# Layer 1's grouped attention as one stream over query tiles, two batches side by side, on one Trainium2 core

## The chip, the cores and the metric

One core of a Trainium2 chip runs the whole program. The metric is the time of one execution in device microseconds; three runs of the kernel before have a median of 3176.02 us.

## The reference, cut to what matters

The program embeds a field and a text into x of shape (4, 576, 64) and runs four layers of attention and feed-forward over it. The change lies in layer 1's second part, whose attention has four query heads on two key heads of width 16, with a rotation of queries and keys by position and a causal mask:

```python
h = _rmsnorm(x, ln1_w)
q = (h @ wq.T).reshape(Bx, Tx, NH, HD).transpose(0, 2, 1, 3)      # NH = 4
k = (h @ wk.T).reshape(Bx, Tx, NKV, HD).transpose(0, 2, 1, 3)     # NKV = 2
v = (h @ wv.T).reshape(Bx, Tx, NKV, HD).transpose(0, 2, 1, 3)
q = q * cos + _rotate_half(q) * sin
k = k * cos + _rotate_half(k) * sin
scores = jnp.einsum('bhtd,bhsd->bhts', q, k) / jnp.sqrt(jnp.float32(HD))
scores = jnp.where(causal[None, None], scores, jnp.float32(-1e+30))
att = jax.nn.softmax(scores, axis=-1)
y = jnp.einsum('bhts,bhsd->bhtd', att, v).transpose(0, 2, 1, 3).reshape(Bx, Tx, Cx)
x = x + y @ wo.T
```

A part of experts follows, which the change leaves alone. Layer 0's second part has a grouped attention of the same kind, with 16 query maps on 4 key heads.

## The kernel before, in words

A batch has 576 tokens, in T = 6 tiles of Q = 96. Float32 products of scores are made from bfloat16 parts: each number is split into three parts, and six pairings of parts are laid side by side, so a head of width 16 becomes 96 rows.

**Layer 1's attention** (`layer1_ffn`, line 1659) runs in a loop of four passes, one per batch (line 2345), each closed by a small stage that clears semaphores on SyncE (`end_of_pass`, line 688). In a pass VectorE copies the normed input, sets constants, TensorE turns all six tiles (line 712) and projects them (line 1722), VectorE copies the result, rotates queries and keys (lines 1696 to 1702) and builds the split stacks (lines 333 to 346), TensorE turns the stacks (line 386), and VectorE and ScalarE copy them to `kT` and `qT` (line 367). Only then does the attention begin (`SplitAttention`, line 284). It needs the maximum of each row of scores first: TensorE computes the scores of a query tile head by head (line 411) and adds the mask by a further matmul with the identity (line 416); VectorE reduces them (line 537), splits the maxima into parts (lines 278 to 281), TensorE turns these (line 425), and ScalarE copies them below `qT` (line 498). Then the scores are computed a second time with keys in the rows (line 435), the maximum subtracted by the extra rows, ScalarE takes the exponential (line 508), and TensorE multiplies by v with a column of ones (line 449), the two key heads in two column groups of 32. The scores of tile t+1 are spread between the steps of tile t. A tile's outputs are copied, turned back (line 456) and divided by the row sums (lines 526, 528). After the last tile the outputs of all six are turned (line 712), multiplied by the output weights (line 726) and added to x (line 1710).

**Layer 0's attention** (`layer0_ffn`, line 765) is one stream over 24 tiles. A plan written out by hand gives each piece of work a slot: 84 slots per batch, one per step of turned scores (line 936), exponential (line 1008) and, every fourth slot, a product in four column groups (line 949). `SCORES_FROM` (line 787) says at which slot a tile's scores begin; projection, split, turns and maxima are placed around it. Each engine walks the slots in order and does what the plan holds for it. The projections are lines 88 to 90, the turns of the stacks line 898, those of the maxima line 924, scores and mask lines 913 and 916, the output's turn line 956, the reductions line 1093, and the repeats that GpSimd copies line 1058.

Both walk fixed orders, so a wait of one instruction holds up everything behind it on its engine.

## Time and profile before

| | |
|---|---|
| median of three runs | 3176.02 us (3169.77 to 3183.59) |
| the profiled execution | 3203.24 us, span 3201.4 us |
| mean granted clock of TensorE | 0.608 of full speed |
| TensorE busy | 2269.2 us, 71% |
| VectorE busy | 1789.7 us, 56% |
| ScalarE busy | 776.0 us, 24% |
| GpSimd busy | 54.2 us, 2% |

Shares of the whole span average over some twenty stages with different limits. For this change the stretch of the stage itself has to be read: busy times of its passes, the order of time in it, and what each engine waited for. A granted clock of 0.50 is the lower of the two levels, 1.2 GHz; 1.00 is 2.4 GHz.

### The profile page before, as it was taken

The numbers are of one execution on the slowest core, as the hardware profiler recorded it, in microseconds if no ns is written. First come the engines' busy times: TensorE is split into PE (matmuls) and PEld (weight loads), VectorE is DVE, ScalarE is ACT, GpSimd is POOL, SyncE is SP. The second block draws the span as 40 slices with busy tenths as digits, with TensorE's granted clock in tenths as the row PEclk, the third lists the DMA queues.
The fourth block names the chain that finished last, engine by engine and source line by source line (L and its number), as shares of the span: only waits on it lengthen the run. The fifth ranks groups of instructions, "written<-read, shape, count | busy, mean of one in ns | idle before, by whom it ended". The sixth has DMA issues, their size and how long they took to land. (4 is left out here: it accounts for less than half of the span.)

```text
span 3201.4 us, 38911 instructions
## 1 busy us (share of the span) xinstructions
PE 2269.2 (71%) x14688; PEld 1499.2 (47%) x14688; DVE 1789.7 (56%) x3687; ACT 776.0 (24%) x1658; POOL 54.2 (2%) x164
## 2 busy tenths in 40 slices
PE   5666745855888889345447776994888887787857
PEld 5665623644444455333433333783233342374646
DVE  2233255455665662743454444555999989864356
ACT  1112220101454453000102222222322341131113
POOL 1000000000010000000000000000000000000000
PEclk9866565555787785555555555996555555585558
DMA  2000020000000000000000000002000000000000
GB/s 74 33 33 1 33 48 1 0 0 1 1 1 1 1 1 1 0 0 0 0 0 1 0 0 0 1 1 70 12 6 6 6 1 0 1 1 0 0 0 8
DMA packets 15342, 27.64 MB, mean 9 GB/s; under 512 B 7739, under 2 KB 13618, under 8 KB 14436
## 3 DMA queue, kind: packets, MB, share of 16 engines
q1 hardware_dynamic: 14675, 25.46, 3.1%
q8 instruction: 106, 1.74, 0.2%
q14 instruction: 49, 0.40, 0.0%
q0 software_dynamic: 512, 0.03, 0.0%
HBM read 22.54 MB, written 2.95 MB: 8 GB/s over the span
## 5 line engine op out<-in xcount | busy, mean ns | idle before, releaser
L1990 DVE TENSOR_REDUCE l2a_score<-ps 128x96 f32<-128x1536 f32 (+2 forms) x252 | 391.8, 1597 | 59.5 <-PE ps L1902 34.4
L1899 PE MATMUL ps<-l2a_moving,l2a_steady 60*128 60x512 bf16 x684 | 243.3, 613 | 57.2 <-ACT l2a_moving L2089 26.6
L1008 ACT ACTIVATE l0f_probs_t<-ps 96x384 f32<-96x384 f32 x336 | 159.4, 489 | 178.7 <-PE ps L936 118.1
L1093 DVE TENSOR_REDUCE l0f_neg_max<-ps 96x1 f32<-96x288 f32 (+4 forms) x240 | 129.2, 552 | 108.8 <-PE ps L916 100.9
L913 PE MATMUL ps<-l0f_kT,l0f_qT 96*96 96x288 bf16 (+4 forms) x448 | 147.8, 371 | 37.5 <-DVE l0f_neg_max L1093 17.7
L936 PE MATMUL ps<-l0f_qT,l0f_kT 99*96 99x384 bf16 x336 | 137.8, 419 | 10.8 <-DVE l0f_qT L1000 9.2
L913 PEld LDWEIGHTS ps<-l0f_kT,l0f_qT 96*96 96x96 bf16 x448 | 62.1, 151 | 113.7 <-DVE l0f_neg_max L1093 38.1
L1943 PEld LDWEIGHTS ps<-l2a_v,l2a_weightT 128*128 128x128 f32 (+3 forms) x400 | 93.4, 321 | 39.7 <-issue 32.5
L1943 PE MATMUL ps<-l2a_v,l2a_weightT 128*128 128x64 f32 (+3 forms) x400 | 109.7, 433 | 0.0
L1920 PE MATMUL ps<-pack_w,l2a_weight 128*128 128x128 f32 x200 | 62.3, 436 | 55.4 <-DVE l2a_weight L2007 47.6
L949 PE MATMUL ps<-l0f_probs_t,l0f_v 96*32 96x384 f32 x672 | 98.6, 670 | 0.6 <-ACT l0f_probs_t L1008 0.6
L2054 ACT ACTIVATE l2a_powers<-l2a_best,l2a_neg_max 128x8 f32<-128x8 f32 x72 | 21.7, 301 | 311.3 <-DVE l2a_neg_max L2012 311.2
L1899 PEld LDWEIGHTS ps<-l2a_moving,l2a_steady 60*128 60x128 bf16 x684 | 35.9, 109 | 128.0 <-DVE l2a_score L1990 62.3
L1920 PEld LDWEIGHTS ps<-pack_w,l2a_weight 128*128 128x128 f32 x200 | 34.5, 211 | 118.2 <-issue 104.7
L712 PE MATMUL ps<-pack_w,y 96*64 96x96 f32 x48 | 9.3, 367 | 112.8 <-DVE y L2264 61.1
L585 PE MATMUL ps<-pack_w,x_all 96*64 96x96 f32 x96 | 16.2, 367 | 101.3 <-DVEq L568 86.4
L537 DVE TENSOR_REDUCE l1f_att_neg_max<-ps 96x1 f32<-96x96 f32 (+5 forms) x96 | 46.2, 501 | 73.7 <-PE ps L416 73.0
L1093 DVE TENSOR_REDUCE l0f_neg_half<-ps 96x1 f32<-96x288 f32 x128 | 54.6, 451 | 51.9 <-PE ps L913 37.3
L1562 DVE TENSOR_TENSOR l1f_experts_hidden<-l1f_experts_silu,ps 85x384 f32<-85x384 f32 x96 | 52.7, 550 | 51.2 <-ACT l1f_experts_silu L1588 51.1
L2470 PE MATMUL ps<-fno_y_fwd,fno_field 128*128 128x48 f32 x256 | 56.1, 414 | 35.3 <-issue 32.0
L508 ACT ACTIVATE l1f_att_probs_t<-ps 96x192 f32<-96x192 f32 x168 | 53.1, 326 | 109.9 <-PE ps L435 86.4
L449 PE MATMUL ps<-l1f_att_probs_t,l1f_v 96*32 96x192 f32 x336 | 71.8, 528 | 8.6 <-ACT l1f_att_probs_t L508 7.8
(619 smaller groups left out, 5028.5 us busy)
## 6 DMA issues: line engine op xcount, KB each, us to landing
fno_mixw<-in_fw_mix SPq DMA_DIRECT2D x4, 2304.0 KB, 7.8
txt_weights<-in_pack_up SPq DMA_DIRECT2D x2, 1294.0 KB, 11.8
l_parts<-l2p_split SPq DMA_DIRECT2D x8, 216.0 KB
l_loose_q<-l_parts SPq DMA_DIRECT2D x24, 72.0 KB, 2.5
l_loose<-l_parts SPq DMA_DIRECT2D x8, 216.0 KB
l_loose<-in_c_sum_moving SPq DMA_DIRECT2D x1, 936.0 KB
l_loose<-in_c_sum_moving SPq DMA_DIRECT2D x1, 864.0 KB
pack_w<-in_pack_w SPq DMA_DIRECT2D x1, 752.0 KB, 4.9
```

The lines of the kernel that those rows point to most:

```text
L449: mm = pe.matmul(self.ps[32 * g:32 * g + 32, 6 + t % 2, 0:E * Q], self.v1[:, k, g, :], self.probs_t[:, (G * r + g) % (2 * G), :, :], start ...
L508: act.activation(self.probs_t[:, j % (2 * self.G), :, :], self.ps[0:Q, 4 + j % 2, 0:self.E * Q].rearrange("p (e n) -> p e n", e=self.E), A ...
L913: mm = pe.matmul(dst[:, h, :], qT[0:96, i % T, m0 + h, :], kT[0:96, b % 2, (m0 + h) // E, k0:k1], start=True, stop=not masked, skip_group_ ...
L936: mm = pe.matmul(dst, kT[:, b % 2, g, Q * k:Q * k + Q], qT[:, i % T, E * g:E * g + E, :], start=True, stop=(k < t))
L949: mm = pe.matmul(ps[32 * g:32 * g + 32, out_bank(i), 0:E * Q], v1[:, b % 2, k, g, :], probs_t[:, (G * r + g) % (2 * G), :, :], start=(k == ...
L1008: act.activation(probs_t[:, j % (2 * G), :, :], ps[0:Q, 4 + j % 2, 0:E * Q].rearrange("p (e n) -> p e n", e=E), ACT.Exp).then_inc(probs_re ...
L1093: dve.tensor_reduce(out, src, AX.X, ALU.max, negate=True).then_inc(reduced, 1)
L1899: mm = pe.matmul(dst, steady[rows_p, b % 2, 128 * t:128 * t + 128], moving[rows_p, b % 2, 512 * u:512 * u + 512], start=True, stop=(u < t))
L1920: mm = pe.transpose(ps[:, 6, 128 * (k % 4):128 * (k % 4) + 128], weight[:, i % 4, 128 * k:128 * k + 128], ident[:, :])
L1943: mm = pe.matmul(ps[:, 7, 0:D], weightT[0:r, i % 2, k, :], v[0:r, b % 2, k, :], start=(k == 0), stop=(k == chunks_of(t) - 1))
L1990: dve.tensor_reduce(score[:, i % 3, R * u0:R * u1], src, AX.X, ALU.max).then_inc(reduced, 1)
L2470: mm = pe.matmul(ps[:, i // 8, 48 * (i % 8):48 * (i % 8) + 48], field[:, i, :], y_fwd[:, :], start=True, stop=True)
```

## The change

The loop over batches goes. The new `layer1_ffn` runs two pairs of batches; a pair's four key heads (two per batch) take the four column groups of a product, and its eight query heads one bank. A plan by slots, like layer 0's, places the work of 12 tiles over 84 slots with a turned score and an exponential each, 42 for a pair, and 27 slots ahead of them. Each tile is turned and projected by itself, rotated on GpSimd, split on VectorE, its repeats copied on GpSimd; the attention outputs are turned, multiplied by the output weights and added to x tile by tile. Where the heads of a score unit share a bank, the mask's matmul comes first and the scores accumulate on it; in layer 0's scores too. The class `SplitAttention` is dropped.

```diff
                 m0, heads, k0, k1 = units_of(t)[u]
                 dst = ps[0:Q, n % 2, 0:heads * (k1 - k0)].rearrange("p (m k) -> p m k", m=heads)
                 masked = k1 == Q * (t + 1)
+                if masked:
+                    pe.matmul(dst[:, :, k1 - k0 - Q:k1 - k0], ident16[:, :], wide(mask16[:, :].unsqueeze(1), [Q, heads, Q]),
+                              start=True, stop=False, skip_group_check=True)
                 for h in range(heads):
                     mm = pe.matmul(dst[:, h, :], qT[0:96, i % T, m0 + h, :], kT[0:96, b % 2, (m0 + h) // E, k0:k1],
-                                   start=True, stop=not masked, skip_group_check=True)
-                if masked:
-                    mm = pe.matmul(dst[:, :, k1 - k0 - Q:k1 - k0], ident16[:, :], wide(mask16[:, :].unsqueeze(1), [Q, heads, Q]),
-                                   start=False, stop=True, skip_group_check=True)
+                                   start=not masked, stop=True, skip_group_check=True)
                 mm.then_inc(scored, 1)
...
-def layer1_ffn(b, x_all, normed):
+def layer1_ffn(x_all, normed):
...
+    G, E, M, PAIRS = 4, 2, 8, B // 2
+    NTILES = PAIRS * T
+    PER_PAIR = T * (T + 1)
+    tiles_all = [(p, t) for p in range(PAIRS) for t in range(T)]
+    tile_at = [PER_PAIR * p + t * (t + 1) for p, t in tiles_all]
+    tile_end = [PER_PAIR * p + (t + 1) * (t + 2) for p, t in tiles_all]
+    steps = [(p, t, k, h) for p, t in tiles_all for k in range(t + 1) for h in range(2)]
...
...
+            return [(m, 1, HALF * h, HALF * h + HALF) for m in range(M) for h in range(2)]
+        n = (4, 2, 1, 1, 1)[t]
+        return [(m, n, 0, Q * (t + 1)) for m in range(0, M, n)]
...
+    SCORES_FROM = (-17, -12, -7, 0, 7, 15, 25)
+    at_slot = {}
...
+    for i, (p, t) in enumerate(tiles_all):
+        start, end = (PER_PAIR * p + SCORES_FROM[t + j] for j in range(2))
+        for before, item in ((10, ("turn_x", i)), (8, ("project", i)), (5, ("split", i)), (2, ("turn", i, 0)),
+                             (1, ("turn", i, 1))):
+            place(start - before, *item)
+        units = units_of(t)
+        for u in range(len(units)):
+            place(start + u * (end - start) // len(units), "score", i, u)
+        place(end, "parts", i)
+        place(end + 1, "turn_max", i)
+        place(tile_end[i] + 5, "turn_ao", i)
+        place(tile_end[i] + 7, "wo", i)
...
+            who, n = emptied_by(round_of[item])
+            eng.wait_ge(emptied_v if who == "V" else emptied_s, n)
         @block.sync
         def _(sp):
             clear_previous(sp, sg.sems)
+        @block.tensor
+        def _(pe):
+            def new_round(item):
+                n = round_of[item]
...
+            def turn(i, r):
+                n = new_round(("turn", i, r))
+                pe.wait_ge(split_ready, i + 1)
+                pe.wait_ge(repeats_ready, i + 1)
+                for h in range(6):
+                    mm = pe.transpose(bank16(n, slice(0, 96), 6)[:, h, :], kq_stack[:, i % 2, 6 * r + h, :], ident16[:, :])
+                mm.then_inc(round_ready, 1)
...
+            def score(i, u):
+                p, t = tiles_all[i]
+                n = unit_of[("score", i, u)]
+                if n >= 2:
+                    pe.wait_ge(reduced, n - 1)
+                if u == 0:
+                    wait_emptied(pe, ("turn", i, 0))
+                    wait_emptied(pe, ("turn", i, 1))
+                m0, heads, k0, k1 = units_of(t)[u]
+                dst = ps[0:Q, n % 2, 0:heads * (k1 - k0)].rearrange("p (m k) -> p m k", m=heads)
+                masked = k1 == Q * (t + 1)
+                if masked:
+                    pe.matmul(dst[:, :, k1 - k0 - Q:k1 - k0], ident16[:, :], wide(mask16[:, :].unsqueeze(1), [Q, heads, Q]),
+                              start=True, stop=False, skip_group_check=True)
+                for h in range(heads):
+                    mm = pe.matmul(dst[:, h, :], qT[0:96, i % T, m0 + h, :], kT[0:96, p, (m0 + h) // E, k0:k1],
+                                   start=not masked, stop=True, skip_group_check=True)
+                mm.then_inc(scored, 1)
...
+            def turned_scores(j):
+                p, t, k, h = steps[j]
+                i = T * p + t
+                if j >= 2:
+                    pe.wait_ge(probs_ready, j - 1)
+                if k == h == 0:
+                    wait_emptied(pe, ("turn_max", i))
+                dst = ps[0:Q, 4 + j % 2, 0:2 * E * Q].rearrange("p (e n) -> p e n", e=2 * E)
+                if k == t:
+                    pe.matmul(dst, ident16[:, :], wide(mask16_t[:, :].unsqueeze(1), [Q, 2 * E, Q]), start=True,
+                              stop=False, skip_group_check=True)
+                for g in range(2):
+                    mm = pe.matmul(dst[:, E * g:E * g + E, :], kT[:, p, 2 * h + g, Q * k:Q * k + Q],
+                                   qT[:, i % T, E * (2 * h + g):E * (2 * h + g) + E, :],
+                                   start=(k < t), stop=True, skip_group_check=True)
+                mm.then_inc(turned_ready, 1)
+            def products(r):
+                p, t, k, _ = steps[2 * r]
+                i = T * p + t
+                pe.wait_ge(probs_ready, 2 * r + 2)
+                if k == 0 and i >= 2:
+                    pe.wait_ge(out_ready, i - 1)
+                for g in range(G):
+                    mm = pe.matmul(ps[32 * g:32 * g + 32, out_bank(i), 0:E * Q], v1[:, p, k, g, :],
+                                   probs_t[:, (G * r + g) % (2 * G), :, :], start=(k == 0), stop=(k == t))
...
+            pe.wait_ge(ones_ready, 1)
+            for slot in range(FIRST, LAST):
+                if 0 <= slot < N_STEPS:
+                    turned_scores(slot)
+                if slot >= 2 and slot % 2 == 0 and slot // 2 <= N_STEPS // 2:
+                    products(slot // 2 - 1)
+                if slot - 2 in tile_end:
+                    turn_out(tile_end.index(slot - 2))
...
+            def exponentials(j):
+                act.wait_ge(turned_ready, j + 1)
+                if j >= 4:
+                    act.wait_ge(product_ready, j // 2 - 1)
+                g = 2 * (j % 4)
+                act.activation(probs_t[:, g:g + 2, :, :].rearrange("p g e n -> p (g e) n"),
+                               ps[0:Q, 4 + j % 2, 0:2 * E * Q].rearrange("p (e n) -> p e n", e=2 * E),
+                               ACT.Exp).then_inc(probs_ready, 1)
...
+            def empty_project(i):
+                p, t = tiles_all[i]
+                n = round_of[("project", i)]
+                act.wait_ge(round_ready, n + 1)
+                if i >= 2:
+                    act.wait_ge(rotated, i - 1)
+                src = ps[0:Q, round_bank(n), 0:256].rearrange("p (h n) -> p h n", h=2)
+                act.activation(kq[:, i % 2, QUERIES, :].rearrange("p (h m) d -> p h (m d)", h=2), src[:, :, 0:64], ACT.Copy,
+                               scale=0.25)
+                act.copy(kq[:, i % 2, KEYS, :].rearrange("p (h m) d -> p h (m d)", h=2), src[:, :, 64:96])\
+                   .then_inc(kq_ready, 1)
+                act.copy(v1[:, p, t, :, 0:16].rearrange("p (h g) d -> p h g d", h=2),
+                         src[:, :, 96:128].rearrange("p h (g d) -> p h g d", g=2)).then_inc(emptied_s, 1)
...
+        @block.gpsimd
+        def _(pool):
+            link = Chain(pool, pchain)
+            for i in range(NTILES):
+                t = i % T
+                pool.wait_ge(kq_ready, i + 1)
+                if i >= 2:
+                    pool.wait_ge(split_ready, i - 1)
+                first, second = kq[:, i % 2, :, 0:8], kq[:, i % 2, :, 8:16]
+                cos12 = wide(cos_t[:, t, :].unsqueeze(1), [Q, 12, 8])
+                sin12 = wide(sin_t[:, t, :].unsqueeze(1), [Q, 12, 8])
+                link(pool.tensor_tensor(ra[:, :, :], first, cos12, ALU.mult))
+                link(pool.tensor_tensor(rb[:, :, :], second, sin12, ALU.mult))
+                link(pool.tensor_tensor(ro[:, i % 2, :, 0:8], ra[:, :, :], rb[:, :, :], ALU.subtract))
+                link(pool.tensor_tensor(ra[:, :, :], second, cos12, ALU.mult))
+                link(pool.tensor_tensor(rb[:, :, :], first, sin12, ALU.mult))
+                pool.tensor_tensor(ro[:, i % 2, :, 8:16], ra[:, :, :], rb[:, :, :], ALU.add).then_inc(rotated, 1)
+                pool.wait_ge(split_ready, i + 1)
+                for heads, to, source in ((KEYS, 2, 0), (KEYS, 5, 0), (KEYS, 1, 4), (QUERIES, 1, 0), (QUERIES, 3, 0),
+                                          (QUERIES, 2, 4)):
+                    ins = pool.tensor_copy(part(i, heads, to), part(i, heads, source))
+                ins.then_inc(repeats_ready, 1)
...
+            def split(i):
+                dve.wait_ge(rotated, i + 1)
+                if i >= 2:
+                    dve.wait_ge(round_ready, round_of[("turn", i - 2, 1)] + 1)
+                both = slice(0, G + M)
+                link(dve.tensor_copy(part(i, both, 0), ro[:, i % 2, :, :]))
+                link(dve.tensor_tensor(kq_rest[:, :, :], ro[:, i % 2, :, :], part(i, both, 0), ALU.subtract))
+                link(dve.tensor_copy(part(i, both, 4), kq_rest[:, :, :]))
+                dve.tensor_tensor(part(i, KEYS, 3), kq_rest[:, KEYS, :], part(i, KEYS, 4), ALU.subtract)
+                dve.tensor_tensor(part(i, QUERIES, 5), kq_rest[:, QUERIES, :], part(i, QUERIES, 4), ALU.subtract)\
...
+            link(dve.memset(v1[:, :, :, :, :], 0.0))
+            link(dve.memset(v1[:, :, :, :, 16], 1.0))
+            dve.memset(kT[96:99, :, :, :], 1.0).then_inc(ones_ready, 1)
...
 layer1_mlp(h_all, x_all, io_all)
-with nc.Fori(0, B) as b:
-    layer1_ffn(b, x_all, io_all)
-    end_of_pass("l1f_end")
+layer1_ffn(x_all, io_all)
```

## Rows read from the trace of the kernel before

**Rows 1.** Busy time by engine in a stretch, first pass; then clock, DMA, GB/s.

```profile
1670.30:1747.50 77.20, 56.10 (x302) 30.25 (x302) 31.20 (x94) 21.59 (x63) 0.00 (x0) 0.50 0.00 1
```

**Rows 2.** Timeline of the stage: start, duration, engine, line, work, idle before and releaser.

```profile
1670.50 0.36 DVE L1681 COPY y<-io_all 96x384 f32 x1 [0.76 <-DVE io_all L149]
...
1673.56 2.87 PE L1722 MATMUL ps<-pack_w,yT 64*96 64x128 f32 x12 [1.48 <-DVE yT L1687]
...
1677.46 0.45 DVE L1696 TENSOR_TENSOR l1f_ra<-l1f_qs,pack_w 96x288 f32<-96x288 f32 x1
...
1682.04 0.35 DVE L281 TENSOR_TENSOR l1f_att_k_stack<-l1f_att_rest,l1f_att_k_stack 96x192 bf16<-96x192 f32 x1
...
1688.22 0.28 PE L411 MATMUL ps<-l1f_att_kT,l1f_att_qT 96*96 96x96 bf16 x1 [0.66 <-ACT l1f_att_qT L367]
...
1693.27 0.36 PE L435 MATMUL ps<-l1f_att_qT,l1f_att_kT 99*96 99x192 bf16 x1
...
1693.58 0.36 PE L435 MATMUL ps<-l1f_att_qT,l1f_att_kT 99*96 99x192 bf16 x1
...
1736.46 0.85 PE L449 MATMUL ps<-l1f_att_probs_t,l1f_v 96*32 96x192 f32 x4
...
1740.51 1.17 PE L712 MATMUL ps<-pack_w,l1f_ao 96*64 96x96 f32 x6 [0.58 <-DVEq L530]
...
1742.52 2.18 PE L726 MATMUL ps<-pack_w,yT 64*96 64x64 f32 x12 [0.84 <-DVE yT L1707]
...
1747.85 0.35 DVE L1681 COPY y<-io_all 96x384 f32 x1 [2.47 <-PEq L682]
...
1970.18 0.86 PE L449 MATMUL ps<-l1f_att_probs_t,l1f_v 96*32 96x192 f32 x4 [0.42 <-ACT l1f_att_probs_t L508]
...
1979.41 1.75 DVE L144 TENSOR_TENSOR l1f_experts_sq<-x_all 96x1536 f32<-96x1536 f32 x1 [2.07 <-PEq L682]
```

**Rows 3.** Stretches of layer 0's middle: exponentials of line 1008; then all engines together.

```profile
910.00:1025.00 115.00, 38.82 (x82) 0.75 0.00 1
1025.00:1140.00 115.00, 38.90 (x82) 0.78 0.00 1
...
sum 230.00, PE 199.38 PEld 109.86 DVE 144.77 ACT 107.01 POOL 17.78; mean PE 99.69 PEld 54.93 DVE 72.39 ACT 53.51 POOL 8.89
```

**Rows 4.** Timeline of layer 0's grouped attention: its entry and the first exponential.

```profile
742.33 1.34 DVE L1117 MEMSET l0f_v<- 96x1536 f32 x1 [0.65 <-PEq L682]
...
748.82 0.36 DVE L95 CAST l0f_stacks<-io_all 96x384 bf16<-96x384 f32 x1
...
754.44 0.38 ACT L1025 ACTIVATE l0f_kq<-ps 96x256 f32<-96x256 f32 x1 [1.35 <-PE ps L90]
...
755.07 0.32 DVE L1077 CAST l0f_kq_stack<-l0f_kq 96x320 bf16<-96x320 f32 x1 [2.69 <-ACT l0f_v L1029]
...
794.85 0.49 ACT L1008 ACTIVATE l0f_probs_t<-ps 96x384 f32<-96x384 f32 x1 [2.77 <-PE ps L939]
```

**Rows 5.** Groups by line on GpSimd: busy us, mean ns of one.

```profile
L1058 POOL COPY l0f_kq_stack<-l0f_kq_stack 96x256 bf16<-96x256 bf16 x72 | 26.0, 398 | 1103.4 <-DVE l0f_kq_stack L1081 1103.4
...
L1058 POOL COPY l0f_kq_stack<-l0f_kq_stack 96x64 bf16<-96x64 bf16 x72 | 14.1, 235 | 0.0
```

**Rows 6.** Timeline of layer 0's grouped attention: single pieces of TensorE's work.

```profile
767.90 1.00 PE L898 MATMUL ps<-ident,l0f_kq_stack 96*96 96x96 bf16 x10 [3.48 <-POOL l0f_kq_stack L1058]
...
773.24 0.80 PE L924 MATMUL ps<-ident,l0f_max_parts 96*3 96x96 bf16 x8
...
1242.42 1.51 PE L949 MATMUL ps<-l0f_probs_t,l0f_v 96*32 96x384 f32 x8
...
1255.50 1.09 PE L956 MATMUL ps<-pack_w,l0f_out_f 128*96 128x128 f32 x4 [0.60 <-ACT l0f_out_f L1015]
```

**Rows 7.** Stretch at layer 0's end: exponentials of line 1008; then all engines.

```profile
1215.00:1253.00 38.00, 15.62 (x35) 0.50 0.00 1
...
1215.00:1253.00 38.00, 35.79 (x151) 11.72 (x149) 7.38 (x21) 16.68 (x37) 0.00 (x0) 0.50 0.00 1
```

More of the change, by code:

```diff
@@ new lines, in empty_turn @@
+                def empty_turn(eng, copy, i, r, done):
+                    p, t = tiles_all[i]
+                    n = round_of[("turn", i, r)]
+                    eng.wait_ge(round_ready, n + 1)
+                    if i >= T:
+                        eng.wait_ge(turned_ready, tile_end[i - T])
+                    src = bank16(n, slice(0, 96), 6)
+                    if r == 0:
+                        copy(kT[0:96, p, :, Q * t:Q * t + Q], src[:, 0:G, :])
+                        copy(qT[0:96, i % T, 0:6 - G, :], src[:, G:6, :]).then_inc(done, 1)
+                    else:
+                        copy(qT[0:96, i % T, 6 - G:M, :], src).then_inc(done, 1)
@@ new lines, in reduce @@
+                    def reduce(i, u):
+                        t = i % T
+                        n = unit_of[("score", i, u)]
+                        m0, heads, k0, k1 = units_of(t)[u]
+                        dve.wait_ge(scored, n + 1)
+                        out = neg_half[:, m0, k0 // HALF:k0 // HALF + 1] if t == T - 1 else neg_max[:, i % 2, m0:m0 + heads]
+                        src = ps[0:Q, n % 2, 0:heads * (k1 - k0)]
+                        if heads > 1:
+                            src = src.rearrange("p (m k) -> p m k", m=heads)
+                        dve.tensor_reduce(out, src, AX.X, ALU.max, negate=True).then_inc(reduced, 1)
@@ new lines, in parts @@
+                    def parts(i):
+                        dve.wait_ge(reduced, units_until(i))
+                        if i >= 2:
+                            dve.wait_ge(round_ready, round_of[("turn_max", i - 2)] + 1)
+                        if i % T == T - 1:
+                            link(dve.tensor_tensor(neg_max[:, i % 2, :], neg_half[:, :, 0], neg_half[:, :, 1], ALU.min))
+                        split3(dve, link, [max_parts[:, i % 2, :, j] for j in range(3)], neg_max[:, i % 2, :], max_rest[:, :])
+                        dve.sem_inc(parts_ready, 1)
@@ new lines, in _ @@
+                    link(dve.memset(v1[:, :, :, :, :], 0.0))
+                    link(dve.memset(v1[:, :, :, :, 16], 1.0))
+                    dve.memset(kT[96:99, :, :, :], 1.0).then_inc(ones_ready, 1)
+                    for slot in range(FIRST, LAST):
+                        if slot - 3 in tile_end:
+                            finish(tile_end.index(slot - 3))
+                        for kind, *which in at_slot.get(slot - 1, ()):
+                            if kind == "turn_x":
+                                i = which[0]
+                                n = round_of[("turn_x", i)]
+                                dve.wait_ge(round_ready, n + 1)
+                                if i >= 2:
+                                    dve.wait_ge(round_ready, round_of[("project", i - 2)] + 1)
+                                dve.tensor_copy(xTs[:, i % 2, :, :], ps[0:D, round_bank(n), 0:2 * Q].rearrange("p (h n) -> p h n", h=2))\
+                                   .then_inc(emptied_v, 1)
+                            elif kind == "turn" and which[1] == 1:
+                                empty_turn(dve, dve.tensor_copy, *which, emptied_v)
+                            elif kind == "wo":
+                                p, t = tiles_all[which[0]]
+                                n = round_of[("wo", which[0])]
+                                dve.wait_ge(round_ready, n + 1)
+                                own = x_all[:, 2 * p:2 * p + 2, t, :]
+                                dve.tensor_tensor(own, own, ps[0:Q, round_bank(n), 0:2 * D].rearrange("p (h n) -> p h n", h=2), ALU.add)\
+                                   .then_inc(emptied_v, 1)
+                        for kind, *which in at_slot.get(slot, ()):
+                            if kind == "split":
+                                split(*which)
+                            elif kind == "parts":
+                                parts(*which)
+                            elif kind == "score":
+                                reduce(*which)
```

419 lines of the change are left out of this document (146 added, 273 removed).

## The prediction

> **What bounds the kernel now.** I read three views. First the four passes of layer 1's grouped attention, each as one stretch [rows 1]; the other three are like the one shown. A pass takes 77.2 us, with TensorE busy 56.1 us, VectorE 31.2 and ScalarE 21.6, at a granted clock of 0.50 throughout. No engine fills the pass: the work is a chain that is handed from engine to engine. Then the timeline of the stage [rows 2]. Layer 1's MLP ends at 1669.74 (0.76 us before the copy of `y` at 1670.50 that opens the first pass), the first score matmul comes only at 1688.22, and from the last product (1970.18) to the last addition into x (2.07 us before 1979.41) there are 7.2 us. Between two passes VectorE idles 2.47 us more. So some 27 us of each pass lie outside the attention proper, in series, four times. What the change replaces runs from 1669.74 to 1979.41, where the experts' norm starts: 309.7 us of the span of 3201.4.
>
> The third view is a stage that is already built as the change builds this one: layer 0's grouped attention, one stream with 84 slots a batch. In two stretches from its middle [rows 3] it does 82 + 82 exponentials in 230 us, 1.402 us a slot, with TensorE busy 87%, VectorE 63%, ScalarE 47%, the clock at 0.75 and 0.78. That is my yardstick: a slot of the new stream holds the same exponential (96x384), the same 384 columns of turned scores, and 92 score units stand over 84 slots, as in layer 0.
>
> **The sum, part by part.** TensorE's work is first put at the lower level of the clock, where two matmuls of 192 columns take 0.31 us [rows 2], so 0.16 us each.
>
> *Masks first, in both layers.* The same matmuls in another order, nothing added or taken, and TensorE's queue hides the weight loads: 0. Bounds: a load laid bare costs at most 0.10 us (ten turns with their loads take 1.00, [rows 6]); on a third of layer 0's 368 score units that is 12 us, and the new order may as well bare one less, so 12 us either way.
>
> *Entry.* Layer 0's stage shows the same three memsets in the sizes of the new tiles, from 742.33 to 748.82, 6.5 us [rows 4]. TensorE and ScalarE wait for the last, so all of it is on the path. Ahead of it 0.8 us, as now.
>
> *Fill.* 27 slots lie ahead of the first turned score. The preparation of tiles 0 to 3 paces them, since two added waits (split on VectorE for GpSimd's rotation, turn on TensorE for GpSimd's repeats) make a ring: copy of the turned x 0.35, two projections 0.96 (a third of 2.87, [rows 2]), ScalarE's copies 0.6 (754.44 to 755.07, [rows 4]), hand-overs 0.3, rotation, split 1.5 (five linked operations of about 0.3; the two-input one on 192 elements takes 0.35, [rows 2]). GpSimd has no two-input operation in this trace; its copies take 235 ns for 64 elements and 398 for 256 [rows 5]. A rotation operation writes 96 elements and reads 192, so I take 0.40 us, nearest to the 256-element copy; bounds 0.235 and twice 0.398. With 0.1 us of hand-over for each of the six linked operations the rotation is 3.0 us, the ring 6.7; four of them 26.8, and the last repeats, turns and remaining score units of tile 2 some 6 more: 32.5 us. Layer 0's fill after its memsets, 748.82 to 794.85 for 42 slots, gives 29.6 for 27. I keep 32.5; bounds 28 and 42 (with 0.8 us operations the ring is 9.1).
>
> VectorE's two-input operations take 0.35 us on 192 and 0.45 on 288 elements [rows 2], so one on 96 would take some 0.25 and GpSimd's 0.40 is 1.6 times that. The Trainium skill, "GPSIMD Engine Reference", section 4.1 "Engine selection", speaks against this part of the change: an elementwise operation with two inputs belongs on VectorE and is about twice as slow on GpSimd. By that ratio, an estimate, an operation takes 0.50 us and a rotation 3.6, and the sum would be some 4 us longer.
>
> *The 84 slots.* TensorE's work at the lower level in 84 slots of layer 0: turned scores and their masks 34.6 us ((84 + 24) x 384 columns), scores and masks 34.6 (41,472 columns), products 21 groups at 1.51 [rows 6] = 31.7, six tiles of 5.65 (three projections of 0.32, two rounds of turns at 1.0, two of maxima at 0.80, output 1.09 [rows 6]) = 33.9: 135 us. After the change: the first two as before, 69.2; products in 42 groups of four column groups of 192. Two column groups of 192 take 0.85 now [rows 2], and four of 384 take 1.51 [rows 6], little over what one alone must; so four of 192 side by side take 0.85 too: 35.7. This is where two batches cost what one does. Twelve tiles of 5.0 (x turned 0.39, projections 0.96, turns 1.2, maxima 0.8, output 0.55, attention output turned 0.39, output weights 0.73: thirds of 1.17, 2.87, 2.18 [rows 2], and layer 0's rounds by their matmuls [rows 6]) = 60. Of these 165 the fill takes 17.6 (four preparations 10.2, scores of tiles 0 to 2 5.8, two maxima 1.6): 147 us are left.
>
> The last tile's scores end at slot 67, and 17 slots follow without any. Layer 0's end without scores does 35 exponentials in 38 us [rows 7], 1.09 a slot: 18.5 us, with 16.6 of TensorE's work in them. The other 131 in 67 slots are 1.95 a slot, against 135/84 = 1.61 in layer 0. I scale the yardstick: 1.402 x 1.95/1.61 = 1.70, so 114 us; together 132. VectorE keeps layer 0's reductions per 84 slots and has twice the tiles, each lighter; with 37% free it covers them. ScalarE gains some 14 us on 55 in 118, covered. Bounds: 157 if the clock stays at 0.50 and TensorE is busy 94% (35.79 of 38, [rows 7]); 95 if it holds the upper level, where layer 0's gaps remain.
>
> *Tail and exit.* From the last product to the last addition 7.2 us now, for six tiles; one tile is left: 5 us. Then 2.1 to the experts' norm, as now. The other pass ends, and SP's clearing of semaphores at each, go away.
>
> Sum: 0.8 + 6.5 + 32.5 + 132 + 5 + 2.1 = 178.9 us for 309.7, 130.8 less. The profiled execution took 3203.2 us, so it would be 3072.4; it lies 27.2 us above the median of the runs, 3176.0, and the same difference gives **3045 us**.
>
> **What queues behind the new waits.** Split stands in VectorE's order ahead of its slot's reductions. If the rotation is late, the reductions wait, TensorE runs two score units ahead and stops, and the turned scores behind stop too, then ScalarE. The rotation starts about seven slots ahead of a tile's scores and split is due at five: two slots of 1.70 us for 3.0 us of rotation. It fits at 0.40 us an operation, with little to spare. If it were out of the way, split's own 1.5 us would be next.
>
> **Rivals.**
> A, the clock stays at 0.50. For it: the passes [rows 1] and layer 0's end [rows 7] are at 0.50 with TensorE busy 73% and 94%. Against it: 0.75 and 0.78 in layer 0's middle [rows 3], which has the same make-up. 157 for 132: 3070 us.
> B, the rotation is late. At 0.8 us an operation it takes 5.4 us, 2 more than the two slots: eight tiles of the main part lose 2 us each, and the fill four times 2.4: +26, 3071 us. With A as well, 3096.
> C, the clock holds the upper level through the slots: 95 for 132, 3008 us. Layer 0 never does so for long on the mean.
> D, the four column groups of a product run one after another: four times 0.64 (an f32 matmul of 192 columns taking four times 0.16) for 0.85, +1.7 us for 42 groups: 3117 us. Against it, four of 384 in 1.51 [rows 6].
> E, slower than before: GpSimd sets the pace. It takes each tile through rotation, a wait for split, and repeats: 6 x (o + 0.1) + 1.8 + 1.6 us. Twelve such rings and 17 us of entry and exit reach 309.7 when a ring takes 24.4 us, at o = 3.4 us; at 4 us the stage takes 353 and the kernel 3219. The nearest row, 0.398, is under an eighth of that [rows 5].
> F, the streams do not overlap and nothing is gained: 3176. Layer 0's stage, of the same make-up, does overlap [rows 3].
>
> **Chances.** Forecast 0.62; A 0.12; B 0.12; A with B 0.03; C 0.06; D 0.02; E 0.02; F 0.01. About 0.5%, 16 us, is what a measurement of this kernel can tell from no change. Faster by more than that: all but E and F, 0.97; within it 0.01; slower 0.02. The range from 3012 to 3085 takes in the forecast with the bounds of fill and reordering, A and B singly, and the nearer part of C; A with B, D, E, F and the rest of C are left out, about 0.12.
>
> **What would show it.** Right: 165 to 200 us from the MLP's end to the experts' norm; 84 exponentials of 96x384, 1.4 to 1.75 us apart on the mean, the first 35 to 45 us after the first memset; products of eight records in 0.8 to 0.95 us; a clock over 0.6 in the middle; layer 0's stage within 10 us of now. Wrong: VectorE idle ahead of split with GpSimd as releaser (B), a clock of 0.50 through the slots (A), GpSimd operations well over 0.5 us, products of 2 us and more (D), or a layer 0 that moved.

## The result and the profile after

The changed kernel took 3083.64 us (median of four runs, 3079.12 to 3097.13), beside 3179.81 us for the kernel before on the same chip: a ratio of 0.9648, 95% interval 0.9607 to 0.9688. It is faster. It lies inside the range of 3012 to 3085 us, 1.4 us under its upper end and 38.6 us above the forecast of 3045. The profiled execution took 3079.12 us (span 3077.3).

From the MLP's end (1662.48: line 149's operation of 1660.73 and its 1.75 us) to the experts' norm (1855.76) are 193.3 us, against 309.7 before and 178.9 in the sum. These are the joints of the stage, in the timeline of the changed kernel (start, duration, engine, line, work, idle before and its releaser):

```profile
1660.73 1.75 DVE L149 TENSOR_TENSOR io_all<-io_all,pack_rows 96x1536 f32<-96x1536 f32 x1
1663.36 1.34 DVE L1770 MEMSET l1f_v<- 96x1536 f32 x1 [0.87 <-DVE io_all L149]
...
1665.91 3.90 DVE L1772 MEMSET l1f_kT<- 3x4608 bf16 x1 [1.02 <-issue]
...
1672.56 0.38 POOL L1712 TENSOR_TENSOR l1f_ra<-l1f_kq,pack_w 96x96 f32<-96x96 f32 x1 [496.58 <-ACT l1f_kq L1671]
...
1674.86 0.38 POOL L1717 TENSOR_TENSOR l1f_ro<-l1f_ra,l1f_rb 96x96 f32<-96x96 f32 x1
...
1678.71 0.38 POOL L1712 TENSOR_TENSOR l1f_ra<-l1f_kq,pack_w 96x96 f32<-96x96 f32 x1 [0.68 <-ACT l1f_kq L1671]
...
1850.05 0.49 ACT L1653 ACTIVATE l1f_probs_t<-ps 96x384 f32<-96x384 f32 x1 [1.12 <-PE ps L1584]
...
1850.58 0.87 PE L1596 MATMUL ps<-l1f_probs_t,l1f_v 96*32 96x192 f32 x8 [0.58 <-ACT l1f_probs_t L1653]
...
1855.16 0.28 DVE L1792 TENSOR_TENSOR x_all<-x_all,ps 96x128 f32<-96x128 f32 x1 [2.04 <-PE ps L1540]
...
1855.76 1.75 DVE L144 TENSOR_TENSOR l1f_experts_sq<-x_all 96x1536 f32<-96x1536 f32 x1 [0.32 <-PEq L418]
```

The three memsets take 6.5 us, as layer 0's do [rows 4]. A rotation is six GpSimd operations of 0.38 us, from 1672.56 to 1675.24: 2.7 us. The next tile's begins 6.15 us after its start, which is the ring of the fill, and the third tile's 6.21 us after that; the fourth's comes only 8.90 us later, GpSimd having waited 3.26 us for ScalarE's copy. The last product (0.87 us for eight records, four column groups) ends at 1851.45, and 4.0 us later the last addition is done; only 0.32 us after that the norm begins, and no pass end stands between.

The slots are where the time went. The next view of the changed kernel is busy time by stretch (us, then PE, PEld, DVE, ACT, POOL with their instruction counts, clock, DMA, GB/s): fill with memsets, all 84 slots, and five pieces of them.

```profile
1663.36:1703.90 40.54, 23.38 (x141) 16.98 (x142) 22.51 (x60) 8.07 (x27) 15.52 (x51) 0.50 0.00 1
1703.90:1850.00 146.10, 140.14 (x969) 88.07 (x967) 65.39 (x203) 60.57 (x152) 27.63 (x93) 0.55 0.00 1
1700.00:1710.00 10.00, 10.00 (x65) 6.47 (x64) 5.30 (x16) 5.85 (x13) 3.06 (x10) 0.50 0.00 1
1710.00:1720.00 10.00, 9.50 (x94) 6.39 (x93) 6.23 (x18) 5.16 (x15) 2.84 (x9) 0.88 0.01 2
1720.00:1730.00 10.00, 8.21 (x80) 5.41 (x78) 6.84 (x22) 4.50 (x11) 1.29 (x6) 0.80 0.01 2
1730.00:1770.00 40.00, 40.00 (x272) 26.82 (x270) 18.42 (x63) 16.73 (x47) 13.10 (x42) 0.50 0.00 1
...
1810.00:1850.00 40.00, 38.40 (x255) 22.21 (x254) 12.07 (x38) 15.93 (x36) 0.00 (x0) 0.50 0.00 1
```

TensorE is busy 140 of 146 us, where a pass of the old kernel had 56.1 of 77.2 [rows 1]: the chain handed from engine to engine is gone, and one engine is the bound. But it is bound at a clock of 0.50, save some 15 us near the beginning, where layer 0's stream stands at 0.75 and 0.78 [rows 3].

The groups by line in the slots say the same from the other engines (busy us, mean ns; idle before, and what ended it):

```profile
L1584 PE MATMUL ps<-l1f_qT,l1f_kT 99*96 99x192 bf16 x166 | 41.6, 355 | 0.0
L1653 ACT ACTIVATE l1f_probs_t<-ps 96x384 f32<-96x384 f32 x83 | 40.2, 488 | 58.3 <-PE ps L1584 58.0
...
L1749 DVE TENSOR_REDUCE l1f_neg_max<-ps 96x1 f32<-96x480 f32 (+4 forms) x45 | 25.3, 569 | 37.6 <-PE ps L1560 37.4 <-DVE l1f_max_parts L281 0.2
```

ScalarE's exponentials wait 58 us and the larger group of VectorE's reductions 37, both for TensorE; TensorE has no idle time ahead of its turned scores.

### The profile page after: what moved, and what is told of

Its sections match the earlier page's. It is cut to its first block and busy times, and to the rows that moved or that the text cites. A ratio compares the mean times of both kernels' runs of the same rounds, so it can differ in the third digit from the quotient of the medians.

```text
span 3077.3 us, 38451 instructions
## 1 busy us (share of the span) xinstructions
PE 2205.5 (72%) x14604; PEld 1479.0 (48%) x14604; DVE 1753.1 (57%) x3576; ACT 759.5 (25%) x1587; POOL 97.6 (3%) x308
## 5 line engine op out<-in xcount | busy, mean ns | idle before, releaser
L673 PE MATMUL ps<-l0f_qT,l0f_kT 99*96 99x384 bf16 x336 | 136.8, 418 | 10.7 <-DVE l0f_qT L737 9.4
L653 PE MATMUL ps<-l0f_kT,l0f_qT 96*96 96x288 bf16 (+4 forms) x448 | 139.6, 355 | 4.0 <-DVE l0f_neg_half L830 3.8
L2013 PEld LDWEIGHTS ps<-l2a_v,l2a_weightT 128*128 128x128 f32 (+3 forms) x400 | 93.4, 321 | 39.7 <-issue 32.5
L650 PE MATMUL ps<-mask,ident 96*96 96x96 bf16 (+2 forms) x304 | 82.7, 272 | 34.6 <-DVE l0f_neg_max L830 18.3
L650 PEld LDWEIGHTS ps<-mask,ident 96*96 96x96 bf16 x304 | 43.9, 145 | 96.6 <-DVE l0f_neg_max L830 44.8
L653 PEld LDWEIGHTS ps<-l0f_kT,l0f_qT 96*96 96x96 bf16 x448 | 64.4, 156 | 32.5 <-DVE l0f_neg_half L830 12.2
L1325 ACT ACTIVATE l1f_experts_silu<-ps 85x384 f32<-85x384 f32 x96 | 46.8, 487 | 116.8 <-PE ps L83 116.8
L795 POOL COPY l0f_kq_stack<-l0f_kq_stack 96x256 bf16<-96x256 bf16 (+1 forms) x144 | 38.9, 318 | 1098.7 <-DVE l0f_kq_stack L818 1098.7
```

The source lines that it names most:

```text
L650: pe.matmul(dst[:, :, k1 - k0 - Q:k1 - k0], ident16[:, :], wide(mask16[:, :].unsqueeze(1), [Q, heads, Q]), start=True, stop=False, skip_gr ...
L653: mm = pe.matmul(dst[:, h, :], qT[0:96, i % T, m0 + h, :], kT[0:96, b % 2, (m0 + h) // E, k0:k1], start=not masked, stop=True, skip_group_ ...
L673: mm = pe.matmul(dst, kT[:, b % 2, g, Q * k:Q * k + Q], qT[:, i % T, E * g:E * g + E, :], start=True, stop=(k < t))
L2013: mm = pe.matmul(ps[:, 7, 0:D], weightT[0:r, i % 2, k, :], v[0:r, b % 2, k, :], start=(k == 0), stop=(k == chunks_of(t) - 1))
```

## The experiments

Four theories were set against each other. **T**: TensorE at the lower level of the clock paces the slots, so its work there is the time. **V**: VectorE and the hand-overs pace them. **B**: the rotation is late, as in rival B of the prediction. **M** says that the new order of masks gave layer 0's stage the 4.9 us that it is shorter (453.1 from first to last exponential, 458.0 before). Each kernel starts from the changed one. The experiments came in three groups, each beside the kernel before on its own chip; a stretch comes from one profiled execution. The lines shown are the slots of layer 1 (or the stage of layer 0 where said), columns as above.

| kernel | ratio to before, interval | layer 0's exponentials, first to last, and clock | memsets to first exponential | 84 slots, and clock |
|---|---|---|---|---|
| the change | 0.9648, 0.9607 to 0.9688 | 453.1, 0.75 | 40.5 | 146.1, 0.55 |
| the change again | 0.9674, 0.9628 to 0.9720 | 436.3, 0.79 | 40.5 | 153.0, 0.50 |
| rotation on VectorE | 0.9678, 0.9618 to 0.9738 | 458.2, 0.73 | 44.0 | 160.9, 0.50 |
| layer 0's masks last | 0.9651, 0.9608 to 0.9695 | 444.8, 0.78 | 40.6 | 153.0, 0.50 |
| no score masks in layer 1 | 0.9662, 0.9607 to 0.9717 | 447.8, 0.77 | 40.5 | 147.5, 0.50 |
| bfloat16 products in layer 1 | 0.9615, 0.9564 to 0.9667 | 437.3, 0.79 | 40.1 | 133.0, 0.50 |
| two column groups | 0.9713, 0.9618 to 0.9807 | 452.8, 0.74 | 40.5 | 177.0, 0.50 |
| no output side in layer 1 | 0.9562, 0.9480 to 0.9645 | 429.6, 0.81 | 40.5 | 141.0, 0.50 |
| wide turned scores in layer 1 | 0.9695, 0.9628 to 0.9763 | 450.5, 0.75 | 40.4 | 153.1, 0.50 |
| narrow matmuls in layer 0 | 0.9733, 0.9678 to 0.9789 | 463.4, 0.72 | 40.5 | 146.2, 0.55 |
| no score masks, ones on GpSimd | 0.9575, 0.9493 to 0.9657 | 445.1, 0.73 | 34.9 | 141.1, 0.55 |
| the same again | 0.9646, 0.9605 to 0.9687 | 449.0, 0.72 | 34.9 | 147.5, 0.50 |
| the same, bfloat16 products | 0.9411, 0.9329 to 0.9493 | 416.0, 0.64 | 35.0 | 128.5, 0.50 |

By its ratio only the last kernel is told from the change: every other interval overlaps the change's own, and that of two column groups leaves open whether it is 2% faster than before. The readings below therefore rest on the stretches. Where layer 1 is the same they repeat well at one clock: the slots took 153.0 us twice at 0.50, and 146.1 and 146.2 at 0.55.

**The change again.**

> The changed kernel once more, beside the next one on the same chip. Ratio 0.960 to 0.970. T (the clock's level and not the code makes the spread between runs): the 84 slots of layer 1 take 145 to 154 us at a clock of 0.50 to 0.55, and layer 0's stage lies between 430 and 460, shorter where its clock is higher.

The same code, and the slots took 7 us more:

```profile
1690.40:1843.40 153.00, 148.47 (x969) 92.49 (x967) 65.48 (x203) 60.79 (x152) 27.48 (x93) 0.50 0.00 1
1690.00:1710.00 20.00, 20.00 (x129) 11.87 (x128) 9.51 (x27) 9.01 (x22) 5.06 (x16) 0.50 0.01 2
```

Here the clock never rose; ratio, slots and layer 0 lie within T's bounds. So the slots come in two lengths, 153 when the clock stays down, as in most profiles, and 146 when it rises once for some 15 us; an experiment has to be read against the one of its own clock.

**Layer 0's masks last.** Only layer 0's order of masks goes back.

```diff
-                        if masked:
-                            pe.matmul(dst[:, :, k1 - k0 - Q:k1 - k0], ident16[:, :], ...
                         for h in range(heads):
...
+                        if masked:
+                            mm = pe.matmul(dst[:, :, k1 - k0 - Q:k1 - k0], ident16[:, :], ...
```

> Layer 0's score units get their masks last again, layer 1 stays as changed. From the first to the last exponential layer 0 took 458 us before the change and 453 after. Theory T (the order of the masks is worth nothing; the 5 us are the clock's): layer 0 lies anywhere from 448 to 460 us and the whole kernel within 0.4% of the changed one, ratio to the kernel before 0.960 to 0.969. Rival M (masks first is what gave the 5 us): layer 0 is back at 457 to 459 us and the ratio 0.0015 higher.

Layer 0 took 444.8 us with the old order and 436 to 453 with the new one in the two profiles of the change. That is under T's bounds of 448 to 460 and further still from M's 457 to 459: M falls, and the order is worth nothing that can be seen. What moves layer 0's stage goes with the clock. Ten profiles hold the same work there (the order of masks apart): that of before, of the change twice, and of the seven experiments in the table that leave layer 0's work alone. Their times follow the clock: 429.6 us at 0.81, 436.3 and 437.3 at 0.79, 444.8 at 0.78, 447.8 at 0.77, 450.5 and 453.1 at 0.75, 452.8 at 0.74, 458.2 and (before) 458.0 at 0.73. Here are the stage before, with the masks last, then with the rotation on VectorE and the masks first, then the shortest:

```profile
794.90:1252.90 458.00, 402.51 (x2716) 213.61 (x2714) 270.85 (x647) 212.50 (x484) 32.33 (x120) 0.73 0.00 1
793.30:1251.50 458.20, 402.85 (x2716) 207.55 (x2714) 270.87 (x647) 212.30 (x484) 32.28 (x120) 0.73 0.00 1
795.40:1225.00 429.60, 372.60 (x2717) 196.90 (x2715) 270.00 (x647) 212.17 (x483) 32.28 (x120) 0.81 0.00 1
```

At one clock the two orders take the same time to 0.2 us. Between 0.73 and 0.81 TensorE's busy time for the same matmuls differs by 30 us and the stage by 29, while VectorE's and ScalarE's stay within a microsecond.

**Rotation on VectorE.** The six operations move from GpSimd to VectorE, just ahead of split.

```diff
-                        link(pool.tensor_tensor(ra[:, :, :], first, cos12, ALU.mult))
...
+                        link(dve.tensor_tensor(ra[:, :, :], first, cos12, ALU.mult))
...
```

> The rotation goes back to VectorE: six linked two-input operations ahead of each split, GpSimd keeps the repeats. In the changed kernel the stage from the MLP's end to the experts' norm takes 193 us, the 84 slots 146 of it. Theory T (TensorE at the lower level of its clock sets the pace of the slots, VectorE is covered): slots within -3 and +6 us, the fill 0 to 4 us shorter or longer. Rival V (VectorE and its hand-overs set the pace): 12 times six operations of 0.25 to 0.30 us come on top, slots +15 to +20 us. Rival B of the prediction (the rotation on GpSimd is late): slots 5 to 15 us shorter.

```profile
1713.30:1874.20 160.90, 150.25 (x969) 92.07 (x967) 77.26 (x251) 60.76 (x153) 10.33 (x48) 0.50 0.00 1
```

VectorE gets 11.8 us more work (77.26 for 65.48), TensorE idles 10.7 us instead of 4.5, and the slots take 7.9 us more; the fill 3.5. B falls: the rotation was not late on GpSimd, and taking it off that engine made the stream longer. The 7.9 us lie between the bounds of T (up to 6) and V (15 to 20), outside both. So T alone is too simple: VectorE's order is near enough to the bound that 12 us more in it cost 8.

**No score masks in layer 1.** The mask's matmul leaves the first pass of scores, which only feeds the row maxima; the turned scores keep theirs.

```diff
-                        if masked:
-                            pe.matmul(dst[:, :, k1 - k0 - Q:k1 - k0], ident16[:, :], ...
                         for h in range(heads):
...
-                                           start=not masked, stop=True, skip_group_check=True)
+                                           start=True, stop=True, skip_group_check=True)
```

> Layer 1's score units, from which only the maximum is taken, lose their mask matmuls; the mask of the turned scores stays, so the maximum is taken over a few keys more and the softmax is the same but for rounding. 9216 columns of TensorE's work go, 7.7 us at the lower level, 5.8 of it in the slots. Theory T: slots 5 to 8 us shorter, if the clock stays at 0.50. Rival V: slots within 2 us.

```profile
1691.00:1838.50 147.50, 142.91 (x908) 86.85 (x906) 65.35 (x203) 60.65 (x152) 27.47 (x93) 0.50 0.00 1
```

TensorE's busy time falls by 5.6 us (148.47 to 142.91) and the slots by 5.5, as T says.

**Bfloat16 products in layer 1.** Exponentials and v are kept in bfloat16, which lowers the precision of the products.

```diff
-                v1 = sg.sb("v1", [Q, PAIRS, T, G, 32])
+                v1 = sg.sb("v1", [Q, PAIRS, T, G, 32], BF16)
...
-                probs_t = sg.sb("probs_t", [Q, 2 * G, E, Q])
+                probs_t = sg.sb("probs_t", [Q, 2 * G, E, Q], BF16)
```

> Layer 1's probabilities and values are kept in bfloat16, so the products of that stage are of lower precision, and a group of four takes one pass in place of the four of f32: about 0.3 us in place of 0.87, 42 times. Theory T: slots 18 to 25 us shorter at a clock of 0.50, and more if the clock changes with it. Rival V: slots less than 6 us shorter.

```profile
1684.50:1817.50 133.00, 127.64 (x805) 87.99 (x803) 65.53 (x203) 60.79 (x153) 27.53 (x93) 0.50 0.00 1
```

TensorE's work falls by 20.8 us, the slots by 20.0, while VectorE's and ScalarE's busy times stay. That is T again, on a piece of work nearly four times as large.

**Two column groups.** The change without its packing of two batches: the second batch's products follow in the same two column groups.

```diff
-                            mm = pe.matmul(ps[32 * g:32 * g + 32, out_bank(i), 0:E * Q], v1[:, p, k, g, :],
+                            mm = pe.matmul(ps[32 * (g % 2):32 * (g % 2) + 32, out_bank(i), E * Q * (g // 2):E * Q * (g // 2) + E * Q], v1[:, p, k, g, :],
```

> The products of layer 1 use two column groups and not four: the second batch of the pair stands beside the first in the same bank, so 42 groups of products take two passes of 192 columns one after the other; an output is turned by four transposes in place of two. This is the change without its packing of two batches side by side. T (TensorE at the lower clock sets the pace of the slots, and four column groups run side by side): a product group takes 0.87 + about 0.64 us, and the 84 slots get 25 to 29 us longer than 153 at a clock of 0.50 (or than 146 at 0.55), so 171 to 182. Rival (rival D of the prediction, the column groups run one after another in any case, or the slots wait for something else): the product records of four column groups are already the sum, the group keeps about 0.87 us and the slots stay within 5 us. Layer 0 is left as it is.

Its slots, and then one product group in its timeline:

```profile
1703.40:1880.40 177.00, 172.47 (x991) 105.88 (x989) 65.76 (x203) 62.45 (x152) 27.48 (x93) 0.50 0.00 1
```

```profile
1767.22 1.50 PE L1596 MATMUL ps<-l1f_probs_t,l1f_v 96*32 96x192 f32 x8
```

A group takes 1.50 us for 0.87, and the slots 24.0 us more than at 0.50 before: one under T's 25 to 29, and a little under the 42 times 0.63 that this makes. Four column groups do run side by side, rival D falls, and the packing is worth 24 us of the slots.

**No output side in layer 1.** The attention outputs are not turned, not multiplied by the output weights and not added to x.

```diff
-                place(tile_end[i] + 5, "turn_ao", i)
-                place(tile_end[i] + 7, "wo", i)
```

> Leaves out a part of the computation: layer 1's attention outputs are not turned, not multiplied by the output weights and not added to x (12 tiles; about 0.39 + 0.73 us of TensorE each at the lower clock, with the addition on VectorE). T: the slots get 13 to 17 us shorter than at the same clock (136 to 140 for 153 at 0.50) and the tail shrinks by 3 to 4 us. Rival V (VectorE and the hand-overs between engines set the pace): under 3 us in the slots. Both: no change ahead of the first exponential. If the clock is higher than 0.50 to 0.55 through the slots, they are shorter by more than that, and the difference is the clock's.

```profile
1682.20:1823.20 141.00, 134.82 (x903) 81.91 (x901) 63.79 (x192) 58.09 (x141) 27.48 (x93) 0.50 0.00 1
```

TensorE has 13.7 us less to do and the slots are 12.0 shorter, one under T's bounds and four times V's. From the last exponential to the norm it takes 3.5 us for 5.7: a saving of 2.2, where 3 to 4 were expected, the rest of the tail staying in series.

**Why the clock stays down.** Two runs asked whether layer 1's matmuls of 192 columns keep it there, where layer 0's have 384 (W). In the first, layer 1's turned scores use one wide matmul; all four heads then meet the first key head, which changes that part of the computation, and the products stay 192 wide. In the second, layer 0's turned scores and products are cut in halves.

```diff
-                        for g in range(2):
-                            mm = pe.matmul(dst[:, E * g:E * g + E, :], kT[:, p, 2 * h + g, Q * k:Q * k + Q],
...
+                        mm = pe.matmul(dst, kT[:, p, 2 * h, Q * k:Q * k + Q], qT[:, i % T, 2 * E * h:2 * E * h + 2 * E, :],
```

> Layer 1's turned scores use one matmul of 384 columns in place of two of 192, as layer 0's do. For that, all four query heads of a slot meet the first key head of the two, so this part of the computation is changed; columns, exponentials and products keep their number. Open is why the clock stands at 0.73 to 0.81 in layer 0's slots and at 0.50 to 0.55 in layer 1's. W (the narrower matmuls keep the clock down): the mean clock of the 84 slots of layer 1 rises to 0.65 or more and they take 115 to 135 us. Rival N (the width has nothing to do with it): clock 0.50 to 0.56, and the slots take 140 to 153 us, at most some 5 less than at the same clock before.

```diff
+                        for f in range(2):
+                            mm = pe.matmul(dst[:, 2 * f:2 * f + 2, :], kT[:, b % 2, g, Q * k:Q * k + Q],
...
+                            for f in range(2):
+                                mm = pe.matmul(ps[32 * g:32 * g + 32, out_bank(i), 2 * Q * f:2 * Q * f + 2 * Q], v1[:, b % 2, k, g, :],
```

> The same question from the other side: layer 0's turned scores and products are cut into matmuls of 192 columns, as layer 1's are; the same columns, twice the matmuls and weight loads, the same values. W (the narrower matmuls keep the clock down): layer 0's clock falls to 0.60 or less from 0.73 to 0.81, and first to last exponential of layer 0 takes 500 us or more. Rival N: clock 0.70 or more, and 430 to 475 us, as in the seven runs of this code or near it.

Layer 1's slots in the first, then layer 0's stage in the second:

```profile
1700.00:1853.10 153.10, 148.53 (x886) 79.61 (x884) 65.58 (x204) 60.87 (x154) 27.48 (x94) 0.50 0.00 1
```

```profile
796.80:1260.20 463.40, 409.52 (x3715) 283.09 (x3713) 270.90 (x647) 212.71 (x484) 32.28 (x120) 0.72 0.01 1
```

W falls on both sides, and the rival N's bounds hold. A thousand matmuls more in layer 0 left its clock at 0.72, just under the 0.73 to 0.81 of the ten profiles, and one wide matmul for two narrow ones left layer 1's slots at 153.1, within a tenth of 153.0.

**A better version?** The score masks leave both layers, and the rows of ones, 3.9 us on VectorE at the head of the fill, are set on GpSimd.

```diff
-                    dve.memset(kT[96:99, :, :, :], 1.0).then_inc(ones_ready, 1)
+                    pool.memset(kT[96:99, :, :, :], 1.0).then_inc(rows_ready, 1)
...
+                        if slot == 0:
+                            pe.wait_ge(rows_ready, 1)
```

> The first pass of scores, which only feeds the row maxima, goes without its masks in both layers (a maximum over more keys serves as well; the turned scores keep their masks), and the rows of ones below the keys are set on GpSimd, so that TensorE waits for them only before the first turned score. T: as with the masks left out in layer 1 alone, the slots take some 5 us less at the same clock (about 147 at 0.50); layer 0 leaves out 36,864 columns of masks, 31 us at the lower level of the clock, and its stage gets 15 to 30 us shorter than the 437 to 458 us seen so far. The rows of ones cost 3.9 us on VectorE ahead of the fill: from the first memset to the first exponential 4 to 5 us less than the 40.5 seen. Rival V: slots and layer 0 within 5 us of before. Ratio to the kernel before near 0.955 by T, 0.963 by V.

> The kernel without the masks of the first pass and with the rows of ones on GpSimd, once more, beside the changed kernel on the same chip. T: 10 to 25 us less than the changed kernel, of which some 5 in layer 1's fill and 5 to 12 in its slots, the rest in layer 0 if the clocks agree; ratio 0.953 to 0.962. Rival V: within 8 us of the changed kernel.

Layer 1 did what T says, in both runs: 5.6 us less ahead of the first exponential and 5.0 to 5.5 less in the slots at the same clock. Layer 0 did not get the 15 to 30 us shorter that T gave it. Its stage, in the second run:

```profile
793.80:1242.80 449.00, 395.33 (x2437) 194.62 (x2435) 269.29 (x647) 212.09 (x483) 32.28 (x120) 0.72 0.00 1
```

With 279 matmuls fewer TensorE is busy 395.33 us at a clock of 0.72; the changed kernel beside it had 379.69 at 0.79. Side by side the medians are 3070.77 and 3076.36 us, 5.6 us apart: not T's 10 to 25, but within V's 8. The intervals overlap, so this version isn't shown to beat the change. That less work goes with a lower clock there is only suggested, by 0.73 and 0.72 in two profiles against 0.73 to 0.81 in ten.

With the products in bfloat16 in both layers (lower precision):

> The kernel of the run without score masks and with the ones on GpSimd, and in both layers the exponentials and v are kept in bfloat16, so a product is one bfloat16 matmul per column group. This lowers the precision of the products. T: 20 us less in the 84 slots of layer 1 (about 127 at 0.50), 40 to 60 less in layer 0 than the same kernel with float32 products, ratio to the kernel before near 0.93. Rival V: layer 0 has other limits (VectorE's reductions at over 60% of its time), and there the gain is under 20 us: ratio near 0.945.

Layer 1's slots lose 19.0 us against 147.5 at the same clock, as T says. Layer 0 loses 29 to 33, between V's under 20 and T's 40 to 60, with its clock at 0.64: again the clock is lower where work was taken out. By the ratio T's 0.93 lies just outside the interval (0.9329 to 0.9493) and V's 0.945 inside; in layer 1 T's number came, in layer 0 it did not.

## Why the prediction missed part of the gain, step by step

*Entry, fill, tail.* 0.9 and 6.5 us for 0.8 and 6.5; the fill 34.1 us after the memsets for 32.5. There two misses nearly cancel: three rings of 6.15, 6.21 and 8.90 make 21.3 us where three of 6.7 make 20.1, and GpSimd's wait of 3.26 us in the third was in no term. The tail, from the last product's start to the end of the addition, took 4.9 for 5. The exit of 2.1 us was not there: 0.32, which points to the end of a pass as its reason.

*Rotation.* 0.384 us an operation for 0.40, which was taken from a copy that writes more. VectorE's, in the run that moves it, takes 254 ns, so GpSimd is 1.5 times slower. The Trainium skill, "GPSIMD Engine Reference", section 4.1 "Engine selection", puts it at about twice, from which the prediction's estimate of 0.50 came; the trace lies between that and parity. Its advice to keep such work on VectorE does not hold for this stream, by the measurement above: the slower engine was the free one.

*Masks first.* Put at 0, and no effect is seen: 458.0 and 458.2 us at one clock.

*TensorE's work in the slots.* 147 us were summed up at the lower level; 148.47 were measured at that level. Products in four column groups were put at 0.85 us and take 0.87. So the work was right.

**The 84 slots, the step that failed.** The prediction scaled layer 0's yardstick of 1.402 us a slot, which had been taken at a clock of 0.75 and 0.78, so it lent layer 1 that clock. The 67 slots with scores took 127 us (first to 68th exponential, 1703.90 to 1831.15) or 134 with the clock down throughout, for 114; the last 17 took 18.9 for 18.5. The whole was 146.1 or 153.0 for 132, 14 or 21 us more. The prediction's own sign for this was the clock, over 0.6 in the middle if right and 0.50 through the slots if wrong; the clock was 0.55 and 0.50. That is rival A, given 0.12: its price, 157 at 0.50 with TensorE 94% busy, was near (153.0 with 97%). The rows against A were layer 0's, and "the same make-up" was the weak reason: the rows of this very stage [rows 1], all at 0.50, were the nearer evidence.

*From the profiled execution to the median.* The sum gave 3072.4 us for a profiled execution, and it took 3079.12. Taking off 27.2 us as the distance between the profiled execution of before and its median made 3045 of it; after the change the profiled execution lies 4.5 under its median. So of the 38.6 us between forecast and median only 6.7 lie between the sum and the profiled execution (the stage took 14.4 more than its sum, the rest of the kernel 7.7 less than before); some 32 come from this step, for which no rival stood. Beside the experiments the kernel before had medians of 3177.88 to 3205.53, so the 3176.02 shown was at the low end of what it gives, and the distance was no property of the kernel. The profile of before had layer 0 at 458.0 us and 0.73, the long end of that stage. By ratio the change saves 3.3 to 3.5%, 104 to 112 us of 3176, and 14 to 21 us missing in the slots account for most of what lacks to 130.8. The range was drawn to hold A, at 3070; that the median with this second error stayed 1.4 us inside it is luck.

*What stays open.* Why the clock stands at 0.75 in one stream and at 0.50 in the other was not settled. Neither the width of the matmuls nor, in layer 1, less TensorE work (the kernels without masks, output side or float32 products) changed it beyond the one rise shown below.

## What to carry to other kernels

A yardstick from another stage brings that stage's clock with it: sum TensorE's work at the lower level, and give the upper one only where rows of the stage itself show it. When one engine is near full, as TensorE here with 97%, cut its work and move work off its neighbours, even onto a slower engine that is idle. And compare changes by ratio to runs beside them, and stage by stage at equal clock, where a single stage wanders by 29 us between executions of the same work.

## What the runs showed of the hardware

In the changed kernel TensorE was busy 40.00 of 40.00 us (1730 to 1770, as the profile models the ends of its matmuls) and the granted clock stood at 0.50 throughout. The Trainium skill, "TensorE: Matmul & The Clock Gate", Part 1, says that the throttled state is the default and that activity releases it; these rows don't agree, since an engine whose records leave no gap was not released.

Whether it rose was not decided by the code. From the first turned score of the slots on, TensorE's timelines in the two profiles of the changed kernel agree to a hundredth of a microsecond until the clock rises in one of them. Here is that one's timeline, then the other's.

```profile
1703.78 0.53 PE L1584 MATMUL ps<-l1f_qT,l1f_kT 99*96 99x192 bf16 x2
...
1711.76 0.52 PE L1510 MATMUL ps<-pack_w,io_all 96*64 96x96 f32 x2
...
1712.48 0.53 PE L1596 MATMUL ps<-l1f_probs_t,l1f_v 96*32 96x192 f32 x8
...
1726.41 0.45 PE L1560 MATMUL ps<-l1f_kT,l1f_qT 96*96 96x288 bf16 x1 [1.20 <-DVE l1f_qT L1644]
```

```profile
1690.25 0.53 PE L1584 MATMUL ps<-l1f_qT,l1f_kT 99*96 99x192 bf16 x2
...
1698.23 0.52 PE L1510 MATMUL ps<-pack_w,io_all 96*64 96x96 f32 x2
...
1699.00 0.87 PE L1596 MATMUL ps<-l1f_probs_t,l1f_v 96*32 96x192 f32 x8
```

7.98 us lie between the first two lines in both; then a product group takes 0.53 us in the one and 0.87 in the other. At the upper level TensorE runs ahead of VectorE, stands idle 1.20 us for a copy, and is at the lower level again after it (from 1730 on the clock above is 0.50); that rise, worth 7 us, came in three of the thirteen profiles of the table, each time some 8 us after the first exponential, and in none a second time.
